# Scan decays stored with the states innermost, and C times step times B formed on GpSimd, in a two-block convolution and selective-scan kernel

### What is the reference?

```python
x = x + L0(_gn(x))
x = x + L1(_gn(x))                      # one 512x512 projection with a bias

# L0:
xz = silu(einsum('oc,bchw->bohw', in_proj_w, x) + in_proj_b)
x_ssm, res, gate = split(xz, 3, axis=1)
xf = silu(depthwise_conv3(x_ssm) + dw_b)
dbc = einsum('oc,bcn->bon', dbc_w, xf) + dbc_b     # per head: dt, B (8 states), C (8 states)
dt = softplus(dbc[:, :, 0]); B_t = dbc[:, :, 1:1+S]; C_t = dbc[:, :, 1+S:]
# x_h, dt, B_t, C_t are gathered by perm, per head
A = -exp(A_log)                                     # (heads, states)
# scan over tokens, per head:
#   h = exp(dt*A) * h + dt*B * x ;  y = sum over states of h*C ;  y += D*x
y = y gathered by the inverse of perm
y = y * silu(gate) + res
return silu(einsum('oc,bchw->bohw', out_proj_w, y) + out_proj_b)
```

### What was edited?

The tile decay changes its order from [state][group, token in chunk] to [token in chunk][group][state], which is the order in which c_rep lies. dsum, dtb, w_end and v_in change with it, so ScalarE writes each state's decays 8 elements apart. GpSimd multiplies c_rep by dtb in place, in two halves per head: for head 0 at the end of its front, for head 1 in slot 6 of the first half. VectorE then multiplies decay by c_rep in one instruction (before: two by c_rep and one by dtb) and reduces over the innermost dimension. MUL, the number of s_mul signals per head, goes from 2 to 1.

```diff
@@ -175,7 +175,7 @@
         idx_step = sb("idx_step", [P, NH * G], U32)
 
         xp = sb("xp", [P, NH, G, ROW])
-        decay = sb("decay", [P, S, G * Q])
+        decay = sb("decay", [P, Q, G, S])
         wide = sb("wide", [P, S * G * Q])
         m_blk = wide[:, 0:G * P].rearrange("p (g c q) -> p g c q", g=G, c=CT)
         v_own = sb("v_own", [P, G, S, CT])
@@ -194,14 +194,14 @@
         nabs = sb("nabs", [P, NH, G])
         lnp = sb("lnp", [P, NH, G])
         dt = sb("dt", [P, NH, G])
-        dtb = sb("dtb", [P, NH, S, G])
-        w_end = sb("w_end", [P, S, G])
-        v_in = sb("v_in", [P, NH, S, G])
+        dtb = sb("dtb", [P, NH, G, S])
+        w_end = sb("w_end", [P, G, S])
+        v_in = sb("v_in", [P, NH, G, S])
 
         x1 = sb("x1", [P, KT, N])
         xn = sb("xn", [P, 2, KT, N], F16)
 
-        xa_hi = decay[:, :, :].rearrange("p s n -> p (s n)").bitcast(F16).rearrange("p (k n) -> p k n", k=KT)
+        xa_hi = decay[:, :, :, :].rearrange("p q g s -> p (q g s)").bitcast(F16).rearrange("p (k n) -> p k n", k=KT)
         xa_lo = wide[:, :].bitcast(F16).rearrange("p (k n) -> p k n", k=KT)
         YG = 4
         yg = sb("yg", [P, YG, C])
@@ -287,6 +287,7 @@
         s_drhs = sem("s_drhs")
         s_cst1 = [sem(f"s_cst1{h}") for h in range(NH)]
         s_crep = [sem(f"s_crep{h}") for h in range(NH)]
+        s_cdt = sem("s_cdt")
         s_ctime = sem("s_ctime")
         s_vsc = sem("s_vsc")
         s_vexp = sem("s_vexp")
@@ -349,7 +350,7 @@
             s, v = b_done(hb, use)
             return s, v - 1
 
-        GN, DT_STEPS, MUL = 5, 3, 2
+        GN, DT_STEPS, MUL = 5, 3, 1
 
 
         def p_scan(b):
@@ -815,7 +816,7 @@
                         act.wait_ge(a_ready, (b + 1) * A_USES + (A_DBCT if not last_batch(b) else 0))
                     after(act, s_mul, hb * MUL)
                     for s in range(S):
-                        nc.scalar.activation(decay[:, s, :], dsum[:, h, :], ACT.Exp, scale=a_row[:, h, s:s + 1]).then_inc(s_dec, 1)
+                        nc.scalar.activation(decay[:, :, :, s], dsum[:, h, :].rearrange("p (q g) -> p q g", q=Q), ACT.Exp, scale=a_row[:, h, s:s + 1]).then_inc(s_dec, 1)
                     if h == 0:
                         after(act, s_link, hb * 3)
                         act.wait_ge(p_ready, p_scan(b) + P_L + 1)
@@ -1163,8 +1164,8 @@
                                 dt[:, :, :].rearrange("p h g -> p (h g)").unsqueeze(2).broadcast_to((P, NH * G, Q)),
                                 tl_upto.unsqueeze(1).broadcast_to((P, NH * G, Q)), ALU.mult).then_inc(s_drhs, 1)
                 for h in range(NH):
-                    ins = V.tensor_tensor(dtb[:, h, :, :], xp[:, h, :, DH + 1:DH + 1 + S].rearrange("p g s -> p s g"),
-                                          dt[:, h, :].unsqueeze(1).broadcast_to((P, S, G)), ALU.mult)
+                    ins = V.tensor_tensor(dtb[:, h, :, :], xp[:, h, :, DH + 1:DH + 1 + S],
+                                          dt[:, h, :].unsqueeze(2).broadcast_to((P, G, S)), ALU.mult)
                 ins.then_inc(s_dt, 1)
 
             def scan_sums(b):
@@ -1175,22 +1176,20 @@
                 V.tensor_tensor(tot_rhs[:, :, :], before_c[0:NCH, :].unsqueeze(1).broadcast_to((NCH, NH, NCH)),
                                 tot[:, :].unsqueeze(2).broadcast_to((NCH, NH, NCH)), ALU.mult).then_inc(s_trhs, 1)
                 after(dve, s_vown, b * NH)
-                V.tensor_tensor(v_in[:, :, :, :], fsum[:, :, :].unsqueeze(2).broadcast_to((P, NH, S, G)),
-                                a_row[:, :, :].unsqueeze(3).broadcast_to((P, NH, S, G)), ALU.mult).then_inc(s_vsc, 1)
+                V.tensor_tensor(v_in[:, :, :, :], fsum[:, :, :].unsqueeze(3).broadcast_to((P, NH, G, S)),
+                                a_row[:, :, :].unsqueeze(2).broadcast_to((P, NH, G, S)), ALU.mult).then_inc(s_vsc, 1)
 
             def scan_d(b):
                 dve.wait_ge(p_ready, p_scan(b) + P_D + 1)
                 after(dve, s_dec, b * NH * S)
-                V.tensor_copy(dsum[:, :, :].rearrange("p h n -> p (h n)"), p_ps[:, :]).then_inc(p_out, 1)
+                V.tensor_copy(dsum[:, :, :].rearrange("p h (q g) -> p h g q", q=Q),
+                              p_ps[:, :].rearrange("p (h g q) -> p h g q", h=NH, g=G)).then_inc(p_out, 1)
 
             def times_c(b, h):
 
-                dve.wait_ge(s_crep[h], (b + 1) * CT * 16)
-                part = decay[:, :, :].rearrange("p s (g q) -> p s g q", g=G)
-                c_all = c_rep[:, :].rearrange("p (q g s) -> p s g q", q=Q, g=G)
-                for g in range(0, G, G // 2):
-                    ins = V.tensor_tensor(part[:, :, g:g + G // 2, :], part[:, :, g:g + G // 2, :], c_all[:, :, g:g + G // 2, :], ALU.mult)
-                ins.then_inc(s_ctime, 1)
+                dve.wait_ge(s_cdt, b * NH + h + 1)
+                flat = decay[:, :, :, :].rearrange("p q g s -> p (q g s)")
+                V.tensor_tensor(flat, flat, c_rep, ALU.mult).then_inc(s_ctime, 1)
 
             def scan_step(b, h, step):
                 hb = b * NH + h
@@ -1199,11 +1198,10 @@
                     dve.wait_ge(s_dec, (hb + 1) * S)
                     dve.wait_ge(s_dt, (b + 1) * DT_STEPS)
                     after(dve, s_wown, hb)
-                    V.tensor_tensor(w_end[:, :, :], decay[:, :, :].rearrange("p s (g q) -> p s g q", g=G)[:, :, :, Q - 1],
-                                    dtb[:, h, :, :], ALU.mult).then_inc(s_wend, 1)
+                    V.tensor_tensor(w_end[:, :, :], decay[:, Q - 1, :, :], dtb[:, h, :, :], ALU.mult).then_inc(s_wend, 1)
 
                     dve.wait_ge(s_vexp, b + 1)
-                    V.tensor_tensor(v_in[:, h, :, :], v_in[:, h, :, :], xp[:, h, :, DH + 1 + S:ROW].rearrange("p g s -> p s g"),
+                    V.tensor_tensor(v_in[:, h, :, :], v_in[:, h, :, :], xp[:, h, :, DH + 1 + S:ROW],
                                     ALU.mult).then_inc(s_vin, 1)
                     if isinstance(b, int) and hb == 1:
                         weight_abs(2)
@@ -1212,15 +1210,10 @@
                 elif step == 1:
                     dve.wait_ge(s_wend, hb + 1)
                     times_c(b, h)
+                elif step == 2:
                     dve.wait_ge(s_ctime, hb + 1)
-                    part = decay[:, :, :].rearrange("p s (g q) -> p (s g) q", g=G)
-                    V.tensor_tensor(part, part, dtb[:, h, :, :].rearrange("p s g -> p (s g)").unsqueeze(2).broadcast_to((P, S * G, Q)),
-                                    ALU.mult).then_inc(s_mul, 1)
-                elif step == 2:
-                    dve.wait_ge(s_mul, hb * MUL + 1)
                     m_sum = d_rhs[:, h, :, :]
-                    V.tensor_reduce(m_sum.rearrange("p g q -> p (g q)"), decay[:, :, :].rearrange("p s n -> p n s"),
-                                    AX.X, ALU.add).then_inc(s_mul, 1)
+                    V.tensor_reduce(m_sum.rearrange("p g q -> p q g"), decay[:, :, :, :], AX.X, ALU.add).then_inc(s_mul, 1)
                     dve.wait_ge(s_mul, (hb + 1) * MUL)
 
                     V.tensor_tensor(m_blk[:, :, :, :], m_sum.unsqueeze(2).broadcast_to((P, G, CT, Q)),
@@ -1392,14 +1385,27 @@
                     nc.gpsimd.tensor_scalar(both[m % 2], x1[:, m, :], cur1[:, 0, m:m + 1], cur1[:, 1, m:m + 1],
                                             ALU.mult, ALU.add).then_inc(s_xnp, 1)
 
+            def c_times_dt(b, h):
+
+                pool.wait_ge(s_dt, (b + 1) * DT_STEPS)
+                pool.wait_ge(s_crep[h], (b + 1) * CT * 16)
+                c_all = c_rep.rearrange("p (q n) -> p q n", q=Q)
+                for q in range(0, Q, Q // 2):
+                    ins = nc.gpsimd.tensor_tensor(c_all[:, q:q + Q // 2, :], c_all[:, q:q + Q // 2, :],
+                                                  dtb[:, h, :, :].rearrange("p g s -> p (g s)").unsqueeze(1).broadcast_to((P, Q // 2, G * S)),
+                                                  ALU.mult)
+                ins.then_inc(s_cdt, 1)
+
             def front(a, b, c):
                 if c is not None:
                     gather(c, 0)
                     normalise(c)
+                if b is not None:
+                    c_times_dt(b, 0)
 
             def spread_chunks(dst, src):
 
-                return nc.gpsimd.tensor_tensor(dst[:, :, :, :], src.rearrange("p s g -> p g s").unsqueeze(3).broadcast_to((P, G, S, CT)),
+                return nc.gpsimd.tensor_tensor(dst[:, :, :, :], src.unsqueeze(3).broadcast_to((P, G, S, CT)),
                                                own_chunk.unsqueeze(1).unsqueeze(1).broadcast_to((P, G, S, CT)), ALU.mult)
 
             def scan_step(b, h, step):
@@ -1416,6 +1422,8 @@
                     spread_chunks(v_own, v_in[:, h, :, :]).then_inc(s_vown, 1)
                 elif step == 3 and isinstance(b, int) and hb == 0:
                     weight_max(1)
+                elif step == LAST_STEP and h == 0:
+                    c_times_dt(b, 1)
 
             def mixing(c, n, slot):
```

### Where does the old version spend its time?

How to read it: one execution, slowest core, us unless ns; L and a number is a source line. 1 busy time by engine, 2 the same in 40 slices (tenths; PEclk the granted TensorE clock), 3 DMA queues, 4 the chain that set the end, 5 groups by cost and what they waited for, 6 DMA issues and landing times. The chain is left out here.

```text
span 1555.3 us, 15999 instructions
## 1 busy us (share of the span) xinstructions
PE 1249.6 (80%) x5389; PEld 630.3 (41%) x5389; DVE 819.7 (53%) x1209; ACT 712.5 (46%) x974; POOL 426.5 (27%) x524
## 2 busy tenths in 40 slices
PE   0645454899989998898899898899889968988986
PEld 0222231454435453445345453545345433543442
DVE  4864572736465556555464656555564525354222
ACT  3333442633772465544572375345563445334223
POOL 0032147110822065202612073204610262104200
PEclk9877676999999999999999999999999988998997
DMA  6205207210643037200742037201711073104001
GB/s 212 82 27 172 54 27 253 64 45 1 205 156 82 1 114 246 54 27 15 250 112 63 0 128 231 54 27 61 246 45 38 14 252 76 48 0 162 28 1 55
DMA packets 83169, 144.81 MB, mean 93 GB/s; under 512 B 25504, under 2 KB 58288, under 8 KB 80944
## 3 DMA queue, kind: packets, MB, share of 16 engines
q1 hardware_dynamic: 69392, 109.45, 22.5%
q0 software_dynamic: 12288, 34.68, 6.8%
q10 hardware_dynamic: 1440, 0.05, 0.1%
HBM read 92.18 MB, written 51.98 MB: 93 GB/s over the span
## 5 line engine op out<-in xcount | busy, mean ns | idle before, releaser
L667 PE MATMUL c_ps<-u,out_w 128*128 128x512 f32 x512 | 229.5, 605 | 3.4 <-DVE u L1265 3.4
L531 PE MATMUL c_ps<-xn,in_w 128*128 128x512 f16 x512 | 200.5, 392 | 38.4 <-ACT gt L860 27.1
L532 PE MATMUL c_ps<-xn,in_w 128*128 128x512 f16 x512 | 200.7, 392 | 0.0
L533 PE MATMUL c_ps<-xn,in_w 128*128 128x512 f16 x512 | 200.4, 391 | 0.0
L531 PE MATMUL a_ps<-decay,in_w 128*128 128x512 f16 x256 | 107.4, 420 | 79.8 <-ACT rows_sb L796 69.6
L879 ACT ACTIVATE rt<-c_ps,out_b 128x512 f32<-128x512 f32 x64 | 44.0, 687 | 235.2 <-PE c_ps L667 235.2
L1436 POOL DMA_INDIRECT rows<-rows_sb,idx_a x128 | 139.3, 1088 | 36.9 <-issue 30.5
L667 PEld LDWEIGHTS c_ps<-u,out_w 128*128 128x128 f32 x512 | 99.6, 196 | 122.1 <-issue 114.9
L1377 POOL DMA_INDIRECT yg<-y_rows,idx_c x128 | 127.2, 994 | 38.1 <-issue 37.0
L1273 DVE TENSOR_TENSOR x<-x,rt 128x512 f32<-128x512 f32 x64 | 44.3, 692 | 172.7 <-ACT rt L879 172.7
L1351 POOL TENSOR_TENSOR rs<-gv,cst 128x4 f32<-128x4 f32 (+1 forms) x11 | 14.7, 1333 | 390.3 <-DVE gv L1072 379.2
(11 more groups left out here) (186 smaller groups left out, 2272.4 us busy)
## 6 DMA issues: line engine op xcount, KB each, us to landing
xp<-rows SPq DMA_DIRECT2D x16, 1092.0 KB, 7.9
xa<-in_x SPq DMA_DIRECT2D x8, 2048.0 KB, 10.2
rows_sb<-c_rows SPq DMA_DIRECT2D x64, 256.0 KB, 4.5
y_rows<-xp SPq DMA_DIRECT2D x16, 1024.0 KB, 4.6
x<-in_x SPq DMA_DIRECT2D x32, 512.0 KB, 4.7
out<-x SPq DMA_DIRECT2D x32, 512.0 KB, 3.3
xn<-in_in_w SPq DMA_DIRECT2D x1, 2048.0 KB, 7.9
rows<-rows_sb,idx_a POOLq DMA_INDIRECT x128, 2.6
```

The costliest lines, as they stand in the source:

```text
L531: nc.tensor.matmul(out, w[:, 0, kt, cols], hi[kt], start=kt == 0, stop=False)
L532: nc.tensor.matmul(out, w[:, 0, kt, cols], lo[kt], start=False, stop=False)
L533: mm = nc.tensor.matmul(out, w[:, 1, kt, cols], hi[kt], start=False, stop=kt == KT - 1)
L667: mm = nc.tensor.matmul(c_ps[c_bank(use)][:, :], out_w[:, kt, m * P:(m + 1) * P], u[:, kt, :], start=kt == 0, stop=kt == KT - 1)
```

### What were the times without the change?

| | |
|---|---|
| median of 3 runs | 1558.07 us (1553.75 to 1559.69) |
| the profiled execution | 1557.13 us, span 1555.3 us |
| TensorE busy | 1249.6 us, 80% of the span |
| VectorE busy | 819.7 us, 53% |
| ScalarE busy | 712.5 us, 46% |
| GpSimd busy | 426.5 us, 27% |
| granted TensorE clock, mean | 0.913 |

### Faster or slower?

Run time went up by 0.53%.

The changed kernel takes 1564.0 us (median of 15 runs, 1556.61 to 1568.53) against 1554.87 us before (15 runs): ratio 1.0053, 95% interval 1.0036 to 1.0069. By the ratio that is 8 us slower, where 1520 us was forecast.

What follows compares the result with a forecast made beforehand. TensorE was taken to bound the steady batches, waiting for VectorE's link_t where the change acts. A gain of 2.5 us per head over 16 heads, 40 us, less 2 us for collisions, led to 1520 us, between 1500 and 1548.

Steps and rivals of the forecast that it cites:

- What bounds the kernel: Steady batches: TensorE bounds them, but waits for VectorE's link_t where the change acts, about 2.15 us per head.
- How much shorter VectorE's chain gets: VectorE's products and reduce before link_t: contiguous operands and no dtb product save 3.9 to 5.3 us per head.
- What that is worth: TensorE's wait for link_t: 2.5 us gained per head, 40 us over 16 heads.
- I take off 2 us for collisions: GpSimd's two added products, about 5 us per head in its idle time: 2 us deducted from the gain.
- the rival: ScalarE's decay writes 32 bytes apart take twice as long: 52 us lost against 40 gained, 1570 us; slower given 0.06.

### Why was the prediction wrong: the gain was real, one cost was put at 2 us and another at nothing?

**The main cause.** The rearrangement is worth 54 us when its two side effects are taken away: with GpSimd's product left out and ScalarE writing to adjacent places (which prices the costs and does not compute the result) the kernel took 1504.58 us, ratio 0.9656. Given back are about 38 us by GpSimd's product, which stops VectorE (left out alone: 0.9807 against 1.0053 of the change), and about 28 us by ScalarE's decays written 32 bytes apart (made adjacent alone: 0.9874). Both together are worth 0.0397, 62 us, against a gain of 54, and the change ends 8 us slower. The intervals of these runs are about 0.003 wide to each side, so each part is known to some 5 us.

**What bounds the kernel: right.** The prediction said that TensorE waits for VectorE's link_t where the change acts. The wait was 39.5 us in the whole span before and 1.2 us after. What was not followed is what TensorE waits for next.

**How much shorter VectorE's chain gets: right.** It put 3.9 to 5.3 us per head; the product by C took 2.29 us and the reduce 2.28 us after, 5.3 us less.

**What that is worth: right in direction, short in size.** The term was 2.5 us for each of 16 heads, 40 us; measured without the side effects it was 54. The forecast counted the wait alone. Of the 53.1 us by which the span fell, 32.6 us were idle time and 20.5 us were busy time of the same 5389 matmuls, at a mean granted clock of 0.930 instead of 0.913. That 40 us met the 39.5 us of the wait so closely was in part luck: 10.8 us of them (7.0 and 3.8) lay in the first batch alone, and the other 14 heads waited 2.05 us each, not 2.5.

**"I take off 2 us for collisions": the step that failed.** The prediction placed GpSimd's product "in time in which it stands idle", and looked only at GpSimd. Its length was estimated well (5 us, measured 4.66), but VectorE was not idle then. VectorE's 0.69 us residual addition became 3.69 us in seven places, the skip additions of D*x that stand behind it came late, and TensorE waited 18.8 us for them in total instead of 1.6. Head 1's product cost 16 us in this way: started only after the skip additions, some 9 us later, with every computing instruction kept, the kernel took 1549.97 us, ratio 0.9952, the same as with head 1's product left out (0.9950). Head 0's product cost the other 22 us, nearly all in three of the seven intervals between batches, where it fell on VectorE's convolution or subtractions ahead of fsum and dsum, the sums of time steps that TensorE needs back: there two subtractions of 1.22 us each took 3.37 and 3.36 us, and TensorE waited 5.13 us for fsum instead of 0.83. The trace before already held the sign. GpSimd's normalisation took 1.19 us in one place and 2.27 us where it met a convolution step of VectorE, and the step after that took 2.02 us for 1.28:

```profile
775.27 1.19 POOL L1392 TENSOR_SCALAR rt<-x,cur 128x1024 f32<-128x1024 f32 x1
...
778.64 2.27 POOL L1392 TENSOR_SCALAR gt<-x,cur 128x1024 f32<-128x1024 f32 x1
778.65 1.28 DVE L1140 SCALAR_TENSOR_TENSOR xf<-rows_sb,conv_w,xf 128x1024 f32<-128x1024 f32 x1
779.97 2.02 DVE L1143 SCALAR_TENSOR_TENSOR xf<-rows_sb,conv_w,xf 128x1024 f32<-128x1024 f32 x1
```

**ScalarE's strided writes: named as the rival, and left out of the sum.** The prediction priced them at 3.3 us per head if each write took twice as long, 52 us in total. They took 1.0 us per head more (eight in 4.31 us instead of 3.28), and cost about 28 us, more than the 16 us of their own length: TensorE waited 41.3 us for the gate activation instead of 27.4 with adjacent writes, and its matmuls were busy 1249.2 us instead of 1237.5. In one place the granted clock fell to half after the longer wait (2.75 us) and matmuls of 0.38 us took 0.64; after the shorter one (1.87 us) it did not fall. By the profiled executions alone the cost is 21.7 us of span (1563.6 less 1541.9), 10.0 us idle and 11.7 us busy, at the lower edge of what the ratios give. A likely cost had been held outside the likeliest case as all or nothing. The Trainium skill, in "Advanced Engine Details and Errata", section "Memory Cachelines", says that SBUF pays a penalty when each access goes to a different line of 16 bytes. By that, the trace agrees in direction for a stride of 32 bytes, at 410 ns going to 539 ns each (3.28 and 4.31 us over eight), well under a doubling.

**The range.** It allowed 1500 to 1548 us. The kernel took 1564.0. The rival's 1570 us was near, but for a sum with one cost too large and the other absent.

**What stays open.** Head 0's product falls on VectorE's subtractions in the last of the three intervals because the C factors land earlier there: that is read from the trace and was not tried, and why it falls on the convolution in the first two was not followed. Nor was a kernel run with head 0's product delayed as well as head 1's, or one that keeps the result and writes the decays adjacent. How the clock's share of each cost divides over its single waits is not shown.

### What carries over to other kernels?

Work moved to an engine with free time is not free if that engine shares something with the one being relieved: read both timelines at the moment when it will run, and ask what stands in the other's queue behind the instruction that is held up. Here the half of the change without GpSimd, the layout alone, was the good one (1536.33 us, ratio 0.9857), since the product moved off VectorE was worth 8 us, nearly all of it in the first batch, and cost 38. When a layout is turned for the reader, price the writer as well, and when several engines take turns ahead of TensorE, count the clock beside the wait.

### What did the hardware show that was not expected?

- Two GpSimd instructions issued back to back held up a VectorE addition for both in seven places of the changed kernel (3.69 us for 0.69). In one steady batch the addition started at 827.57 us and the pair at 826.03. In other places VectorE got in between them: in the first batch two convolution steps, 1.28 us each elsewhere, took 3.24 and 3.25 us, one behind each half, and GpSimd's pair took 5.66 us for 4.66. There the first step started 0.2 us after the pair. Why the order differs is not shown. The timeline:

```profile
152.95 5.66 POOL L1394 TENSOR_TENSOR rows_sb<-rows_sb,dtb 128x1024 f32<-128x1024 f32 x2 [24.89 <-DMA rows_sb<-c_rows]
...
153.16 3.24 DVE L1141 SCALAR_TENSOR_TENSOR xf<-rows_sb,conv_w,xf 128x1024 f32<-128x1024 f32 x1
156.44 3.25 DVE L1144 SCALAR_TENSOR_TENSOR xf<-rows_sb,conv_w,xf 128x1024 f32<-128x1024 f32 x1
```

- A VectorE operation with a single large input was held up too: a tensor_scalar of 128 x 1024 took 2.84 us beside the product, and 0.80 us in the same place without it.
- VectorE's reduce over 8 states fell from 3.67 us with the states 1024 bytes apart to 2.28 us with them adjacent, for the same 2048 elements, although its 256 results went from adjacent places to places 128 bytes apart.
